# Graph layer and routed experts: the last batch's aggregation in two halves by token blocks, on two banks each

## What was changed

The second half of the last batch's aggregation goes over two token blocks at a time: blocks 4 and 5 over all `c` into bank 1, then blocks 6 and 7 over all `c` into bank 5. The ranks of the batch before and the first tile step stand between the two. ScalarE makes the first tile's copy before the evictions, and evicts blocks 4 and 5 on a semaphore of their own. The Relu and the exponential of the last batch's first half move behind tile steps 0 and 1, VectorE's residual of that half behind tile steps 3 and 4, and the later pieces of the last batch two tile steps on. In ScalarE's part `tile_step` is moved up unchanged.

```diff
         hom_ps = bank[0:2]
+        late_hom_ps = [bank[1], bank[1], bank[5], bank[5]]
...
+            def aggregate_late(b, par, half):
+
+
+                pe.wait_ge(hom_read, 2 * b)
+                for c in range(T):
+                    for j in (2 * half, 2 * half + 1):
+                        at = (c * T + HALF + j) * P
+                        m = pe.matmul(late_hom_ps[j][:, j * P:(j + 1) * P], adj_sb[:, par, at:at + P],
+                                      proj_sb[:, par, c, 0:D], start=(c == 0 and j % 2 == 0), stop=(c == T - 1),
+                                      skip_group_check=True)
+                    if half == 1 and c % 2 == 1:
+                        m.then_inc(adj_used, 1)
+                if half == 0:
+                    m.then_inc(late_hom_ready, 1)
...
             def last_step(b, par, tile_step):
 
                 aggregate(b, par, 0, range(0, 7))
                 turn_x1(b - 1, 1 - par, range(2))
                 aggregate(b, par, 0, range(7, T))
                 router(b - 1)
-                aggregate(b, par, 1, range(0, 6))
+                pe.wait_ge(proj_read, T * B)
+                pe.wait_ge(tables_ready, 1)
+                aggregate_late(b, par, 0)
                 ranks(b - 1)
-                pe.wait_ge(tables_ready, 1)
                 pe.wait_ge(s_wexp, 16)
                 tile_step(-1, R - 2)
-                aggregate(b, par, 1, range(6, T))
+                aggregate_late(b, par, 1)
 
             def step(b, par, r):
 
@@ -770,15 +788,15 @@
             def beside(tau):
...
-                if tau == 3:
+                if tau == 5:
                     pe.wait_ge(proj_read, T * B)
                     turn_x1(B - 1, 1, range(0, 1), [last_ps])
-                if tau == 8:
+                if tau == 10:
                     pe.wait_ge(x1_t_ready, 2 * B - 1)
                     turn_x1(B - 1, 1, range(1, 2), [None, last_ps])
-                if tau == 10:
+                if tau == 12:
                     router(B - 1, last_gate_ps)
-                if tau == 18:
+                if tau == 20:
                     ranks(B - 1, last_rank_ps, last_total_ps)
 
             last_step(B - 1, 1, tile_step)
...
-            def last_step(b, par, r):
-
-                hom_evac(b - 1, 1 - par, r - 1 + par, 1)
-                elu_exp(b - 1, 1 - par, 1)
-                gate(b, par)
-                turned_evac(b - 1)
-                hom_evac(b, par, r, 0)
-                second_norm(b - 1, 1 - par, r - 1 + par, range(0, HALF))
-                prob_exp(b - 1)
-                second_norm(b - 1, 1 - par, r - 1 + par, range(HALF, T))
-                copy_rows(b - 1, 1 - par)
-                elu_exp(b, par, 0)
-                hom_evac(b, par, r, 1)
...
+            def late_evac(par, blocks):
+
+                for j in blocks:
+                    m = act.activation(z_sb[:, par, HALF + j, :], late_hom_ps[j][:, j * P:(j + 1) * P], ACT.Copy,
+                                       scale=roots[:, 1 - par, DEG, HALF + j:HALF + j + 1])
+                if blocks[-1] == HALF - 1:
+                    m.then_inc(hom_read, 1)
+
+            def last_step(b, par, r):
+
+                hom_evac(b - 1, 1 - par, r - 1 + par, 1)
+                elu_exp(b - 1, 1 - par, 1)
+                gate(b, par)
+                turned_evac(b - 1)
+                hom_evac(b, par, r, 0)
+                second_norm(b - 1, 1 - par, r - 1 + par, range(0, HALF))
+                prob_exp(b - 1)
+                second_norm(b - 1, 1 - par, r - 1 + par, range(HALF, T))
+                copy_rows(b - 1, 1 - par)
+                tile_step(-1, R - 2)
+                act.wait_ge(late_hom_ready, 1)
+                late_evac(par, range(0, 2))
+                act.wait_ge(adj_used, QT * B)
+                late_evac(par, range(2, HALF))
...
+                if tau == 0:
+                    negated(B - 1, 1, 0)
+                if tau == 1:
+                    negated_exp(B - 1, 0)
+                if tau == 5:
                     negated(B - 1, 1, 1)
-                if tau == 4:
+                if tau == 6:
                     negated_exp(B - 1, 1)
-                if tau == 5:
+                if tau == 7:
                     turned_evac(B - 1, [last_ps], range(0, 1))
-                if tau == 9:
+                if tau == 11:
                     turned_evac(B - 1, [None, last_ps], range(1, 2))
-                if 12 <= tau < 14 or 15 <= tau < 21:
-                    t = tau - 12 if tau < 14 else tau - 13
+                if 14 <= tau < 16 or 17 <= tau < 23:
+                    t = tau - 14 if tau < 16 else tau - 15
                     second_norm(B - 1, 1, B // 2 - 1, range(t, t + 1))
-                if tau == 14:
+                if tau == 16:
                     prob_exp(B - 1)
-                if tau == 21:
+                if tau == 23:
                     copy_rows(B - 1, 1)
 
-            run_tiles(act, step_and_store, -2, beside, (C_TURN + 1,), start_storing)
+            run_tiles(act, step_and_store, -1, beside, (C_TURN + 1,), start_storing)
...
                 place_rows(b - 1, 1 - par)
-                residual(b, par, 0)
...
                 if 0 <= tau < 3:
                     combine(b, 1, 1, range(tau, tau + 1))
                 if 3 <= tau < 5:
-                    row_stats(b, 1, range(0, HALF), range(tau - 3, tau - 2))
+                    residual(b, 1, 0, range(tau - 3, tau - 2))
                 if 5 <= tau < 7:
-                    residual(b, 1, 1, range(tau - 5, tau - 4))
+                    row_stats(b, 1, range(0, HALF), range(tau - 5, tau - 4))
                 if 7 <= tau < 9:
-                    row_stats(b, 1, range(HALF, T), range(tau - 7, tau - 6))
-                if 8 <= tau < 12:
+                    residual(b, 1, 1, range(tau - 7, tau - 6))
+                if 9 <= tau < 11:
+                    row_stats(b, 1, range(HALF, T), range(tau - 9, tau - 8))
+                if 10 <= tau < 14:
                     last_roots = range(VAR_X1, VAR_X1 + 1)
-                    inverse_roots(B, 0, last_roots, parts=range(tau - 8, tau - 7) if tau < 11 else range(3, 5))
-                if tau == 12:
+                    inverse_roots(B, 0, last_roots, parts=range(tau - 10, tau - 9) if tau < 13 else range(3, 5))
+                if tau == 14:
                     router_scores(b, 1, last_gate_ps)
-                if tau == 13:
+                if tau == 15:
                     top_scores(b)
-                if 14 <= tau < 17:
+                if 16 <= tau < 19:
                     fresh()
-                    top_experts([range(0, 2), range(2, 5), range(5, T)][tau - 14])
-                if tau == 17:
+                    top_experts([range(0, 2), range(2, 5), range(5, T)][tau - 16])
+                if tau == 19:
                     choose_experts(b)
-                if tau == 18:
+                if tau == 20:
                     choose_ids(b, 1, r)
-                if tau == 20:
+                if tau == 22:
                     place_rows(b, 1, last_rank_ps, last_total_ps)
-                if 22 <= tau < 22 + REST_PARTS:
-                    rest_table(tau - 22)
+                if 24 <= tau < 24 + REST_PARTS:
+                    rest_table(tau - 24)
```

More of the change, by code:

```diff
@@ L210, in build @@
         hom_ready, hom_read = sem("hom_ready"), sem("hom_read")
+        late_hom_ready = sem("late_hom_ready")
         x1_ready = sem("x1_ready")
@@ L866, in copy_rows, with tile_step @@
                 act.dma_start(payload[:, par, 1, :, 0:D], payload[:, par, 0, :, 0:D]).then_inc(copied[par], 16)
+            def tile_step(i, c):
+                tau = R * i + c
+                known = isinstance(tau, int)
+                t = tau + 2
+                if not known or t < TILES:
+                    act.wait_ge(rt_turned, t + 1)
+                    act.activation(rt_t[:, c % 2, :], bank[4][:, 0:P], ACT.Copy).then_inc(rt_t_ready, 1)
+                t = tau - 1
+                if not known or t >= 0:
+                    act.wait_ge(y_biased, t + 1)
+                    act.activation(y_out[:, (c - 1) % R, :], y_b[:, (c + 1) % 2, :], ACT.Copy,
+                                   scale=rt[:, (c - 1) % R, D + 1:D + 2]).then_inc(y_scaled, 1)
+                t = tau + 1
+                if not known or 0 <= t < TILES:
+                    act.wait_ge(h_ready[0], t + 1)
+                    for j in range(HC // 2):
+                        m = act.activation(h_t[:, (c + 1) % 2, j * P:(j + 1) * P],
+                                           bank[2 * (c % 2)][:, j * P:(j + 1) * P], ACT.Relu,
+                                           bias=w1[:, (c + 1) % R, H + j:H + j + 1])
+                    m.then_inc(h_t_ready[0], 1)
+            def late_evac(par, blocks):
[4 more added lines that the diff above has]
+                    m.then_inc(hom_read, 1)
             def last_step(b, par, r):
@@ L922, in _ @@
             last_step(B - 1, 1, B // 2 - 1)
```

## The program it belongs to

```python
x = x + gnn(layernorm(x), adj)        # x: (8, 1024, 128), adj: (8, 1024, 1024)
x = x + ffn(layernorm(x))

# gnn: norm = (sum(adj, -1) + 1e-6) ** -0.5
f_hom = (adj @ ((x @ theta) * norm)) * norm
f_het = x @ W_h
gate = sigmoid(x @ W_t + b_t)
out = elu(gate * f_hom + (1 - gate) * f_het)

# ffn: 8 experts of width 512, 2 per token
topk_scores, topk_idx = top_k(x @ Wg.T + bg, 2)
combine = softmax(topk_scores) at topk_idx, 0 elsewhere
out = sum over e of combine[e] * (relu(x @ W1[e].T + b1[e]) @ W2[e].T + b2[e])
```

## Where the time went without the edit

| | |
|---|---|
| median of 3 runs | 519.93 us (518.93 to 522.05) |
| the profiled execution's own time | 519.71 us |
| its span in the profile | 517.9 us |
| TensorE matmuls (PE) | 482.9 us busy, 93% of the span |
| TensorE weight loads (PEld) | 443.4 us, 86% |
| VectorE (DVE) | 354.4 us, 68% |
| ScalarE (ACT) | 264.4 us, 51% |
| GpSimd (POOL) | 267.1 us, 52% |
| chain that ended last | PE 80%, DVE 9%, DMA 4% |
| mean granted clock of TensorE | 0.981 |

### One profiled run, no edit

How to read it: one execution, slowest core, us unless ns; L and a number is a source line. 1 busy time by engine, 2 the same in 40 slices (tenths; PEclk the granted TensorE clock), 3 DMA queues, 4 the chain that set the end, 5 groups by cost and what they waited for, 6 DMA issues and landing times.

```text
span 517.9 us, 15388 instructions
## 1 busy us (share of the span) xinstructions
PE 482.9 (93%) x4328; PEld 443.4 (86%) x4329; DVE 354.4 (68%) x1567; ACT 264.4 (51%) x801; POOL 267.1 (52%) x300
## 2 busy tenths in 40 slices
PE   3997999999999999989999999999999999999940
PEld 1694788888888888989999999999999999999930
DVE  3666878878787888987676775545555557777735
ACT  1305364646465555556576555555555555555520
POOL 3000005747474747477667777777555545554430
PEclk9999999999999999999999999999999999999985
DMA  7986259997969592575878788787777698999548
GB/s 247 411 344 278 97 193 354 316 397 246 326 217 327 192 333 93 148 252 151 244 199 250 232 230 231 224 255 221 216 207 215 207 306 269 330 325 309 169 165 308
DMA packets 74544, 129.91 MB, mean 251 GB/s; under 512 B 10496, under 2 KB 42496, under 8 KB 70784
## 3 DMA queue, kind: packets, MB, share of 16 engines
q1 hardware_dynamic: 62672, 106.63, 64.7%
q0 software_dynamic: 8448, 17.45, 9.4%
q10 hardware_dynamic: 3376, 5.24, 2.8%
HBM read 98.21 MB, written 22.69 MB: 233 GB/s over the span
## 4 chain that ended last, share of the span: by engine, by line
PE 80%; DVE 9%; DMA 4%; issue 3%; SPq 2%; ACT 1%; DVEq 0%; POOL 0%; POOLq 0%
PE bank L751 23%; PE bank L765 22%; PE bank L593 14%; PE bank L580 6%; PE bank L560 4%; PE bank L741 3%; PE bank L629 3%; PE bank L534 2%; DMA adj_sb<-in_adj_t 2%; DMA adj_sb<-expert_out 1%; PE bank L526 1%; DVE stats L1028 1%; PE bank L608 1%; SPq L358 1%; DVE z_sb L1142 1%
## 5 line engine op out<-in xcount | busy, mean ns | idle before, releaser
L477 POOL DMA_INDIRECT routed<-payload,slot x128 | 131.2, 1025 | 141.1 <-DVE slot L1232 98.8
L499 POOL DMA_INDIRECT expert_out<-adj_sb x136 | 131.7, 969 | 91.1 <-ACT adj_sb L938 63.9
L751 PE MATMUL bank<-w_sb,adj_sb 128*128 x1088 | 144.8, 276 | 0.0
L765 PE MATMUL bank<-adj_sb 128*128 128x128 f32 x1088 | 143.7, 275 | 0.0
L751 PEld LDWEIGHTS bank<-w_sb,adj_sb 128*128 128x128 f32 x1088 | 132.2, 192 | 1.4 <-issue 0.6
L765 PEld LDWEIGHTS bank<-adj_sb 128*128 128x128 f32 x1088 | 132.4, 192 | 0.0
L593 PEld LDWEIGHTS bank<-proj_sb,adj_sb 128*128 128x128 f32 x896 | 109.9, 193 | 15.9 <-DVE proj_sb L1119 2.9
L1466 DVE TENSOR_SCALAR adj_sb<-bank,adj_sb 128x128 f32<-128x128 f32 x272 | 82.9, 347 | 54.1 <-PE bank L765 52.7
L593 PE MATMUL bank<-proj_sb,adj_sb 128*128 128x128 f32 x896 | 112.5, 278 | 2.2 <-DVE proj_sb L1119 2.2
L938 ACT ACTIVATE adj_sb<-adj_sb 128x128 f32<-128x128 f32 x136 | 54.6, 402 | 111.2 <-DVE adj_sb L1455 111.2
L944 ACT ACTIVATE adj_sb<-bank,adj_sb 128x128 f32<-128x128 f32 x272 | 82.4, 353 | 0.4 <-PE bank L765 0.4
(11 more groups left out here) (137 smaller groups left out, 421.5 us busy)
## 6 DMA issues: line engine op xcount, KB each, us to landing
adj_sb<-in_w1b_t SPq DMA_DIRECT2D x136, 258.0 KB
adj_sb<-in_adj_t SPq DMA_DIRECT2D x32, 1024.0 KB, 8.6
adj_sb<-routed SPq DMA_DIRECT2D x136, 65.0 KB
adj_sb<-expert_out SPq DMA_DIRECT2D x14, 512.0 KB
x<-in_x SPq DMA_DIRECT2D x8, 512.0 KB, 7.0
x_t_sb<-in_x_t SPq DMA_DIRECT2D x8, 512.0 KB, 5.7
x<-z_sb SPq DMA_DIRECT2D x8, 512.0 KB, 4.8
out<-x ACTq DMA_DIRECT2D x7, 512.0 KB, 4.3
```

What stands on the lines that cost most here:

```text
L477: pool.indirect_dma_start(routed[:, :], bass.IndirectOffsetOnAxis(ap=slot[:, par, k, t:t + 1], axis=0), payload[:, par, k, t, :], None).th ...
L499: pool.indirect_dma_start(expert_out[:, :], bass.IndirectOffsetOnAxis(ap=dest[:, s:s + 1], axis=0), y_out[:, s, :], None).then_inc(returne ...
L751: m = pe.matmul(bank[6 + (c + 1) % 2][:, 0:D], h_t[:, (c + 1) % 2, j * P:(j + 1) * P], w2_sb[:, cols(col + j * D, D)], start=(j == 0), sto ...
L765: m = pe.matmul(bank[2 * (c % 2) + half][:, j * P:(j + 1) * P], w1[:, (c + 1) % R, n * P:(n + 1) * P], rt_t[:, (c + 1) % 2, :], start=True ...
```

## Measured

Run time stayed within half a per cent, down by 0.33%.

Over 22 runs of each the changed kernel took 518.63 us (517.01 to 519.64) and the kernel before 520.18 us (518.85 to 523.28): a ratio of 0.9967, with an interval from 0.9954 to 0.998. By this ratio that is 1.7 us less, from 1.0 to 2.4.

What follows compares the result with a forecast made beforehand. TensorE was taken to bound the kernel. Its 1.96 us wait vanishes and a new one of about 0.9 us comes, in sum minus 0.9 to 1.0 us: 519.0 us, 0.9 us less than before, range 517.5 to 520.6.

Steps and rivals of the forecast that it cites:

- The wait that goes: After the last batch's aggregation, TensorE's idle time before turning token tile 1 should vanish: minus 1.96 us.
- The wait that comes: Before the ranks, now after 32 instead of 48 matmul records, TensorE waits about 0.9 us for the chosen experts.
- The sum: Old wait gone, new wait added: tile 1's turn starts at about 231.1, not 232.07; minus 0.9 to 1.0 us.
- the ranks and tile 0's turn: Between the two pairs of blocks on TensorE, after the new wait: 0.39 us, from 227.77 to 228.16.
- the 32 records behind them: TensorE's matmul records after tile 0's turn: 0.12 us each, ending at about 231.1, where tile 1's turn starts.
- Activations and later pieces beside the tiles: Activations between tiles, 0.63 us each, fit ScalarE's 0.82 us wait per tile; steps two tiles on are not waited for.
- The way to the other side: Extra VectorE and ScalarE work at first tiles stalls TensorE; slots two tiles later (4.2 us) delay scatters: about 524 us.

## Looking back

### Why the prediction was right

The forecast was 519.0 us (517.5 to 520.6), within 1% of before; measured were 518.63 us against 520.18, a ratio of 0.9967 (0.9954 to 0.998). That range would have held an unchanged kernel too, so the time alone proves little; the steps below are judged from the traces. There, times are counted from the first matmul of the second half of the last batch's aggregation to the turn of a tile, that is, to TensorE's transpose of its 128 routed rows.

**The main cause.** Before the change TensorE stood idle for 1.96 us behind the last batch's last aggregation matmul, because the copy of tile 0 stood in ScalarE's order behind a Relu, an exponential and four evictions. Tile 0's first layer reads this copy, and tile 1's turn writes the bank that it empties. In the old kernel's timeline (741 the turns, 934 the copy):

```profile
...
228.02 0.31 PE L741 MATMUL bank<-ident,adj_sb 128*128 128x128 f32 x1
...
231.63 0.29 ACT L934 ACTIVATE adj_sb<-bank 128x128 f32<-128x128 f32 x1
...
233.16 0.27 PE L741 MATMUL bank<-ident,adj_sb 128*128 128x128 f32 x1
...
```

The change puts that copy ahead of them all, so that TensorE works on tile 0 while ScalarE finishes. With this one reordering alone in the old kernel, the turn of tile 2 came at 9.90 us, against 10.99 before and 9.87 with the whole change. That was one trace; in whole times the gain of this reordering alone is not shown, as it was timed once, at 518.56 us beside 518.25 for the old kernel. In the changed kernel with the Relu and the exponential put between the last evictions and tile 1's copy, tile 2 came at 11.04 and the whole kernel took 0.9998 times the old one's time (0.9974 to 1.0022). Each engine takes its work in the order written, and that order is what the change is about. The Trainium skill, *PSUM — Partial Sum Buffer*, "Engine vs sequencer instructions", calls the queues of ScalarE, VectorE and GpSimd strict first in, first out. The traces agree: at 231.63 in the old kernel ScalarE copies a tile that had been turned at 228.02, right behind the evictions; the tile had waited 3.3 us with nothing missing.

**The wait that goes** (forecast minus 1.96 us): right, it is gone from the trace. But the prediction counted three moves as if all were needed (activations away, copy ahead, two evictions early by the split into two pairs of blocks). At tile 2 the copy alone gives 1.09 us, the move of the activations alone 0.46, both without the split 1.55 (turn at 9.44 us). The split gains nothing of its own: added to the early copy alone it moves tile 2 from 9.90 to 9.87, added to both it moves tile 2 back from 9.44 to 9.87.

**The wait that comes** (forecast 0.9 us before the ranks, for the chosen experts): right. The profile shows 0.78 us of idle time, and tile 1's turn came 0.94 us later than in the same kernel without the split (8.73 against 7.79). It is the split's price, since only 32 matmul records and not 48 stand before the ranks. With the ranks moved behind 8 more records it was gone and tile 2 came at 8.97 us. The split is there to let two evictions run under the matmuls, and for this it takes two banks. The Trainium skill, *PSUM — Partial Sum Buffer*, "PSUM bank collisions raise a hardware error", warns that two engines must not access one bank in the same partitions at the same time. No run here does that.

**The sum** (forecast 0.9 to 1.0 us): tile 1 was turned 8.73 us after the first matmul of the half, against 9.90, a gain of 1.17; the forecast had about 8.9. Two of its terms were off and partly made up for each other: the ranks and tile 0's turn took 0.56 us (227.32 to 227.88) and not 0.39, the 32 records behind them 3.57 us (227.88 to 231.45) and not 3.9. That the sum came so near is luck to this extent. The step that was missed is the one after it. The prediction stopped at tile 1's turn and took the rest of the tiles as unchanged; from tile 2's to tile 3's turn the changed kernel needs 1.28 us and the old one 1.00. That takes 0.28 us of the gain back. Of it the trace shows 0.19 us in which the weight load before the turn waited for nothing that it names; the cause is not settled. It is not the activations between the tiles: with them at their old place the step was as long (1.28). It took 1.00 us in all three traces in which tile 0 is copied behind the evictions, 1.13 with the early copy alone, 1.20 with the split undone, 1.13 with the ranks behind 8 more records, and 1.26 to 1.28 in the four others; so part of it appears with the early copy alone. So 0.84 us are left at tile 3 and 0.8 at the last turn, somewhat below the forecast, while the timed difference of 1.7 us (1.0 to 2.4) lies above it.

**Activations and later pieces beside the tiles** (forecast: they fit, nobody waits): right as far as the traces show. With the Relu, the exponential, VectorE's residual and all later pieces at their old places, and split and early copy kept, tile 40 was turned at 85.84 us against 85.82.

**The way to the other side** (extra work at the first tiles and slots two tiles later hold up the scatters and the tiles that read them, 524 us): it did not come; the waits of TensorE for rows from device memory are 0.8 and 0.5 us in two traces of the changed kernel, and 0.5 and 1.1 us in two traces of the old one.

### What to carry to other kernels

Where one phase hands over to the next, look at what an in-order helper engine has between the last result of the old phase and the first copy of the new one. Put the short copy that starts the bottleneck engine ahead of the long cleaning up; that alone was worth 1.09 of 1.12 us at tile 2's turn here. And when a block of matmuls is regrouped, check what was hidden behind it: the split moved the ranks 16 records forward and laid a wait of 0.78 us open. Two kernels that avoid this wait and keep the rest of ScalarE's new order turned tile 2 earlier than the change does: at 9.44 us with the split undone and at 8.97 us with the ranks 8 records later, against 9.87. In whole times they can't be told apart from it.

A gain of about 1 us in 520 is read from the trace, from one landmark near the change to another, and not from whole runs.

### What was not expected of the hardware

From the first matmul of the last batch's second half to the turn of tile 3, some 12 us, two traces of one program agree within 0.02 us, but that matmul itself started anywhere from 221.63 to 223.00 us of the span in ten traces whose kernels have the same work in the same order before it, and the kernel before timed against itself gave 1.0027 (0.9999 to 1.0054). Between tiles 40 and 60 the ten traces needed from 39.08 to 39.86 us for the same work of TensorE, a spread as large as the wait that the split laid open. Nothing here explains it.
